# The softmax tile is turned in place in two buffers, and weight splits, later norms and the passage to the MLP are placed anew

## The chip, the cores and the metric

One Trainium2 chip, of which the kernel uses one core. The metric is the device time of one execution in microseconds (us), taken as the median of several runs. A profiled execution gives a trace beside it.

## The reference

Four sequences of 512 tokens and width 512, in fp32. A first layer adds to each token a vector that depends only on the sequence, normalises, and adds the input. The second is a transformer block with an adaptive norm; nearly all the work lies there, and is:

```python
ada = (timestep_embed @ ada_w + ada_b)[:, None, :]
shift1, scale1, gate1, shift2, scale2, gate2 = jnp.split(ada, 6, axis=-1)
x1 = _ln(x) * (1.0 + scale1) + shift1
qkv = (x1 @ qkv_w + qkv_b).reshape(Bc, Tc, 3, H, DH)      # 16 heads of 128
attn = softmax(einsum('bthd,bshd->bhts', q, k) * DH ** -0.5)
attn_out = einsum('bhts,bshd->bthd', attn, v).reshape(Bc, Tc, INNER)
x = x + gate1 * (attn_out @ out_w + out_b)
x2 = _ln(x) * (1.0 + scale2) + shift2
h = gelu(x2 @ ffn_w1 + ffn_b1)                            # width 2048
x = x + gate2 * (h @ ffn_w2 + ffn_b2)
```

## The kernel before, in words

**Precision.** Every large product is made of three matmuls: each operand is split into a high part (the engine's fp32r type) and a low part (what the high part lacks), and high x high, high x low and low x high are summed in PSUM. So each tensor that a product reads needs two more operations: a cast (`hi`, on ACT) and a subtraction (`lo` or `low_part`, on DVE or POOL). Weights are split by POOL, in four pieces of a cast (L646) and a subtraction (L648) each: `split_pieces` reads the SBUF buffer `raw`, into which SP loads one 1 MB weight at a time, and writes `W`, which has four places named MQ, MK, MV, MO.

**Order.** 64 heads are numbered n = 0..63: four groups g of four heads, and in a group the four batches b, so that n = 16 g + 4 b + h. `pe_order` writes the whole order of TensorE's tiles out by hand, and each other engine walks the same list, with further work hung behind named tiles by the tables `ACT_EXTRA` and `DVE_EXTRA`. The step of one head is `K` and `Q` (12 matmuls each), `D` of head n-4 (probabilities x V, 12), `S` (scores, four tiles t of 3). After each fourth head come a clump of `V` (48) and `Y` (output projection of an earlier batch, 48). `X` are tiles in which TensorE transposes the normalised input of a batch. The MLP has tiles `H` (first product, tile j of 512 columns) and `Z` (second). All other tiles than S and H rotate through four PSUM banks: a tile can begin when DVE has read the tile four before it.

**The way of a head's softmax.** DVE takes the row maximum of each score tile (L1035), ACT the exponential into `prob` (L835, three slots of 128 x 512), DVE the reciprocal of the sum (`inv`, L1040), POOL multiplies (`normalise`, L699), DVE transposes 32 x 32 blocks out of `prob` into the one buffer `X` (`turn`, L1047). SP then stores `X` to `p_mid` in HBM (`send_out`, four DMAs) and reads it back as `rawT` one head later (`bring_back`, four DMAs, each after the low part of the same tile of the head before). ACT casts it to `probT` (`cut`, L842), POOL takes the low part (L704), and four heads later `D` uses it. `turn` 0 of a head waits until all four stores of the head before have landed, since there is one `X`:

```python
if t == 0 and n:
    dve.wait_ge(p_stored, 16 * TT * n)
```

**Stage 0 and the passage.** In the first group, DVE makes the norm of batches 1 to 3 between the heads (`sum`, `aff`, `mom`, `hat0`), and in the last group the norm after the attention (`res`, `hat1`; POOL adds in `add_xx`, SP loads the kept input with `load_x_back`). At the end of attention POOL splits the MLP's first weights (w1, w2) into places of `W` that are no longer read, and the MLP's H and Z tiles are interleaved with the last D and Y.

## Time and profile before

| | us |
|---|---|
| three runs, median (lowest to highest) | 1675.48 (1672.11 to 1676.61) |
| the profiled execution | 1673.39 |
| its span, first to last instruction | 1671.7 |
| PE busy | 1514.1 (91%) |
| PE weight loads busy | 1200.0 (72%) |
| DVE, POOL, ACT busy | 888.8, 756.7, 568.2 |

Busy PE is not PE at its peak: matmuls overlap, and the granted clock falls to half in some places. A matmul of this kernel (128x128 by 128x512) takes 226.7 ns in a stretch that is full and at full clock: from 1383.03 us to the end of the Z tiles, 48 of them take 10.88 us. So a stage is read by counting its matmuls: what it is longer than that count times 226.7 ns is lost, to waits or to a low clock.

### The profile page before, as it was taken

What the parts mean: (1) busy time and instruction counts of PE and PEld (TensorE: products, weight loads), DVE (VectorE), ACT (ScalarE), POOL (GpSimd) and SP (SyncE); (2) the same over time, 40 slices, a digit from 0 to 9 for tenths busy, and PEclk for the clock granted to TensorE, in tenths of its full rate; (3) what the DMA queues carried; (4) which work ended last, traced back from release to release, by engine and by line L of the source; (5) the groups of instructions that cost most, each with busy time, mean ns of one, the idle gap of its engine ahead of it and who ended that gap; (6) DMA issues with size and microseconds to landing.
All of it is one profiled execution on the core that took longest, in us unless ns stands there. A gap on an engine that the chain in (4) does not pass through costs nothing.

```text
span 1671.7 us, 18130 instructions
## 1 busy us (share of the span) xinstructions
PE 1514.1 (91%) x6414; PEld 1200.0 (72%) x6414; DVE 888.8 (53%) x1585; ACT 568.2 (34%) x1166; POOL 756.7 (45%) x791
## 2 busy tenths in 40 slices
...
GB/s 337 133 83 162 204 163 147 157 221 173 214 113 161 159 149 225 152 172 153 119 210 147 203 194 115 197 116 240 78 176 232 43 209 289 127 126 126 101 113 102
DMA packets 218379, 273.34 MB, mean 164 GB/s; under 512 B 12704, under 2 KB 143840, under 8 KB 215208
## 3 DMA queue, kind: packets, MB, share of 16 engines
...
## 4 chain that ended last, share of the span: by engine, by line
PE 48%; DVE 16%; DMA 12%; POOL 10%; SPq 5%; ACT 4%; issue 3%; DVEq 0%; POOLq 0%
PE ps_m L1159 35%; PE ps_s L1159 11%; DMA p_mid<-X 11%; POOL probT L704 4%; SPq L432 4%; DVE X L1047 4%; POOL prob L699 3%; DVE QK L994 2%; DVE neg_max L1035 2%; ACT prob L835 1%; POOL W L648 1%; DVE stats L923 1%; ACT QK L794 1%; DVE raw L871 1%; DVE acc L957 1%
## 5 line engine op out<-in xcount | busy, mean ns | idle before, releaser
L704 POOL TENSOR_TENSOR probT<-rawT,probT 128x512 fp32r<-128x512 f32 x256 | 332.5, 1301 | 336.9 <-ACT probT L842 336.2
L1159 PE MATMUL ps_m<-xT,W 128*128 128x512 f32 x1536 | 365.0, 393 | 9.1 <-DVE xT L992 9.1
L1159 PEld LDWEIGHTS ps_m<-xT,W 128*128 128x128 f32 x1536 | 291.7, 190 | 72.9 <-DVE xT L992 11.8
L1047 DVE STREAM_TRANSPOSE X<-prob 128x512 f32<-128x512 f32 x256 | 179.5, 701 | 178.3 <-DMA p_mid<-X 145.8
L835 ACT ACTIVATE prob<-ps_s,neg_max 128x512 f32<-128x512 f32 x256 | 176.6, 690 | 254.0 <-DVE neg_max L1035 253.5
L699 POOL TENSOR_SCALAR prob<-prob,row_inv 128x512 f32<-128x512 f32 x256 | 178.2, 696 | 160.9 <-DVE row_inv L1040 159.7
L1159 PE MATMUL ps_s<-QK 128*128 128x512 f32 x768 | 204.4, 412 | 25.3 <-DVE QK L994 25.2
L1159 PE MATMUL ps_m<-probT,V 128*128 128x512 f32 x768 | 196.4, 399 | 32.2 <-POOL probT L704 31.1
L1159 PEld LDWEIGHTS ps_s<-QK 128*128 128x128 f32 x768 | 147.7, 197 | 71.5 <-DVE QK L994 40.8
L1159 PE MATMUL ps_m<-W,xT 128*128 128x512 f32 x768 | 183.3, 399 | 14.6 <-POOL W L648 14.6
L1159 PEld LDWEIGHTS ps_m<-probT,V 128*128 128x128 f32 x768 | 142.7, 190 | 74.5 <-POOL probT L704 39.7
L1159 PEld LDWEIGHTS ps_m<-W,xT 128*128 128x128 f32 x768 | 148.2, 193 | 47.3 <-issue 15.8
L1159 PE MATMUL ps_m<-W,O 128*128 128x512 f32 x768 | 177.0, 389 | 1.7 <-DVE V L992 1.7
L1159 PE MATMUL ps_s<-xT,W 128*128 128x512 f32 x768 | 176.8, 389 | 0.0
L1159 PEld LDWEIGHTS ps_m<-W,O 128*128 128x128 f32 x768 | 143.9, 188 | 32.7 <-DVE V L992 2.9
L1035 DVE TENSOR_REDUCE neg_max<-ps_s 128x1 f32<-128x512 f32 x256 | 166.6, 671 | 0.7 <-PE ps_s L1159 0.5
L1159 PEld LDWEIGHTS ps_s<-xT,W 128*128 128x128 f32 x768 | 144.1, 188 | 29.9
L794 ACT ACTIVATE QK<-ps_m,cols 128x512 fp32r<-128x512 f32 x128 | 83.8, 685 | 223.0 <-PE ps_m L1159 223.0
L842 ACT CAST probT<-rawT 128x512 fp32r<-128x512 f32 x256 | 150.5, 614 | 19.1 <-DMA rawT<-p_mid 18.8
L994 DVE SCALAR_TENSOR_TENSOR QK<-ps_m,cols,QK 128x512 fp32r<-128x512 f32 x128 | 94.7, 740 | 102.4 <-ACT QK L794 102.2
L851 ACT ACTIVATE X<-ps_s,cols 128x512 f32<-128x512 f32 x64 | 44.2, 690 | 267.4 <-PE ps_s L1159 267.4
L646 POOL TENSOR_SCALAR W<-raw 128x512 fp32r<-128x512 f32 x96 | 63.5, 662 | 155.6 <-DMA raw<-in_L_cond_ffn_w 132.5
...
## 6 DMA issues: line engine op xcount, KB each, us to landing
p_mid<-X SPq DMA_DIRECT2D x256, 256.0 KB, 4.6
rawT<-p_mid SPq DMA_DIRECT2D x256, 256.0 KB, 4.4
...
raw<-in_L_cond_qkv_w SPq DMA_DIRECT2D x12, 1024.0 KB, 6.8
raw<-in_L_cond_ffn_w SPq DMA_DIRECT2D x8, 1024.0 KB, 8.5
acc<-in_x SPq DMA_DIRECT2D x4, 1024.0 KB, 8.0
ada_raw<-in_L_cond_ada_w SPq DMA_DIRECT2D x4, 1024.0 KB, 11.3
```

The source lines that it names most:

```text
L432: sp.dma_start(p_mid[n % SLOTS_D, :, :, q, :].rearrange("s k e -> k s e"), x_out[SQ * q:SQ * q + SQ]).then_inc(p_stored, 16)
L646: nc.gpsimd.tensor_scalar(hi, src, 1.0, 1.0, ALU.mult, ALU.mult).then_inc(w_hi, 1)
L699: nc.gpsimd.tensor_scalar(prob[:, at % SLOTS_P, :], prob[:, at % SLOTS_P, :], row_inv[:, t:t + 1], 1.0, ALU.mult, ALU.mult).then_inc(norm_ ...
L704: nc.gpsimd.tensor_tensor(probT[:, LO, j, :], rawT[:, j, :], f(probT[:, HI, j, :]), ALU.subtract).then_inc(c_lo, 1)
L794: nc.scalar.activation(dst, bank, ACT.Identity, bias=bias).then_inc(hi_done, 1)
L835: nc.scalar.activation(prob[:, at % SLOTS_P, :], ps_s[:, t, :], ACT.Exp, bias=neg_max[:, t:t + 1], accum_out=row_sum[:, t:t + 1]).then_inc ...
L842: nc.scalar.copy(probT[:, HI, j, :], rawT[:, j, :]).then_inc(c_hi, 1)
L851: nc.scalar.activation(x4[:, j, :], four[j], ACT.Gelu, bias=cols[:, 3 * H + 4 * (n // B) + j:3 * H + 4 * (n // B) + j + 1]) \
L994: v.scalar_tensor_tensor(out=dst, in0=bank, scalar=bias, in1=f(hi_part), op0=ALU.add, op1=ALU.subtract).then_inc(m_free, 1)
L1035: v.tensor_reduce(neg_max[:, t:t + 1], ps_s[:, t, :], axis=AX_X, op=ALU.max, negate=True).then_inc(max_done, 1)
L1047: v.transpose(x_turned[:, :, t, :], prob[:, at % SLOTS_P, :].rearrange("p (s c) -> p s c", c=SQ)) \
L1159: last = mm(out_ap, stationary(a, k), moving(c, k), start=(k == 0 and n == 0), stop=(k == last_k - 1 and n == len(PAIRS) - 1))
```

## The change

`X` goes. `prob` becomes two buffers, each with all four tiles of one head: ACT writes the exponential in the places that the turned tile will have (16 runs of 32 elements), POOL normalises and DVE turns there in place. The wait moves: not `turn` 0 but the first exponential of head n waits, on ACT, for the stores of head n-2. `inv` and `turn` stand one place later in DVE's order. The split of MV is spread over the steps m = 0..3 of a group (before: all four pieces at m = 3), and the last pieces of MV and MO stand ahead of a step's normalisation. Sums of batch 1 are made by POOL; sums, affine steps and hats of batches 2 and 3 hang behind `O` and `V` tiles; the `X` tiles of a later batch stand between `Y` tiles. At the passage w1 goes to MQ and w2 to MV; both loads come earlier, POOL splits w1 ahead of the last head's normalisation, `res` and `hat1` of all batches have other places, and the kept input of batch 2 is loaded into `raw`. To fit, two padding tensors and half of a DMA scratch go.

```diff
             y, vv = clump_tiles(n)
-            steps += vv + y
             if g == 0 and b < B - 1:
-                steps += x(0, b + 1)
+                steps += vv + y[:2] + x(0, b + 1, 0, 2) + y[2:3] + x(0, b + 1, 2, 4) + y[3:]
+            else:
+                steps += vv + y
...
         return [("H", u, j) for j in range(j0, j1)]

...
     steps += x(1, 1) + d(NH - 4) + hh(0, 0, 2) + d(NH - 3) + hh(0, 2, 4) + d(NH - 2) + z(0, 0, 2) + d(NH - 1) + z(0, 2, 4)
-    steps += hh(1, 0, 2) + [("Y", G - 1, B - 1, i) for i in range(TT)] + hh(1, 2, 4)
-    steps += z(1, 0, 2) + x(1, 2) + z(1, 2, 4) + hh(2) + z(2, 0, 2) + x(1, 3) + z(2, 2, 4) + hh(3)
+    steps += hh(1) + [("Y", G - 1, B - 1, i) for i in range(TT)] + x(1, 2)
+    steps += z(1, 0, 2) + hh(2) + z(1, 2, 4) + x(1, 3) + z(2) + hh(3)
     for u in range(3, B * JG):
...
     return steps

...
     _next = clump_tiles(_n)[1][:2] if clump(_n) else (("K", _n + 1), ("Q", _n + 1))
-    put(DVE_EXTRA, ("S", _n, 1), ("inv", _n, 0))
-    put(DVE_EXTRA, ("S", _n, 2), ("inv", _n, 1), ("turn", _n, 0))
-    put(DVE_EXTRA, ("S", _n, 3), ("inv", _n, 2), ("turn", _n, 1))
-    put(DVE_EXTRA, _next[0], ("inv", _n, 3), ("turn", _n, 2))
+    put(DVE_EXTRA, ("S", _n, 2), ("inv", _n, 0))
+    put(DVE_EXTRA, ("S", _n, 3), ("inv", _n, 1), ("turn", _n, 0), ("inv", _n, 2))
+    put(DVE_EXTRA, _next[0], ("inv", _n, 3), ("turn", _n, 1), ("turn", _n, 2))
     put(DVE_EXTRA, _next[1], ("turn", _n, 3))
...

...
-put_stage0(1, [("V", 0, 0, 0), ("V", 0, 0, 1), ("Q", 0), ("V", 0, 0, 2)],
-           [("K", 1), ("Q", 1), ("V", 0, 0, 3), ("K", 2)], [("Q", 2)] * 4)
+put_stage0(1, [("V", 0, 0, 1)] * 4, [("V", 0, 0, 2)] * 2 + [("V", 0, 0, 3)] * 2, [("S", 2, 3)] * 4)
 for _b in (2, 3):
...
     _y, _v = clump_tiles(_n - 1)
-    put_stage0(_b, [("K", _n - 4), ("Q", _n - 4), ("K", _n - 3), ("Q", _n - 3)],
-               _v[1:] + _y[:1], [_y[1], _y[1], _y[2], _y[2]])
-for _b in (0, 1):
-    _n = NH - SLOTS + HG * (_b + 1)
-    _y, _ = clump_tiles(_n + 3)
+    put_stage0(_b, [("O", _n - 8)] * 2 + [("O", _n - 7)] * 2, [("O", _n - 6), ("O", _n - 5), _v[0], _v[1]],
+               [_v[2], _v[2], _v[3], _v[3]])
+RES_AT = [clump_tiles(NH - 9)[0], clump_tiles(NH - 5)[0], [("O", NH - 4), ("H", 0, 1), ("O", NH - 3), ("H", 0, 3)],
+          [("Y", G - 1, B - 1, i) for i in range(TT)]]
+HAT1_AT = [[("O", NH - 10)] * 2 + [("O", NH - 9)] * 2, [("V", G - 1, B - 1, i) for i in range(TT)],
+           [("Z", 0, 2)] * 2 + [("Z", 0, 3)] * 2, [("H", 2, i) for i in range(TT)]]
+for _b in range(B):
     for _i in range(TT):
-        put(DVE_EXTRA, _y[_i], ("res", _b, _i))
-        put(DVE_EXTRA, (("K", _n + 5), ("Q", _n + 5), ("K", _n + 6), ("Q", _n + 6))[_i], ("hat1", _b, _i))
-for _i in range(TT):
-    put(DVE_EXTRA, ("H", 1, _i), ("res", 2, _i))
-    put(DVE_EXTRA, ("Z", 1, _i // 2), ("hat1", 2, _i))
-    put(DVE_EXTRA, (("Z", 1, 2), ("Z", 1, 3), ("H", 2, 0), ("H", 2, 1))[_i], ("res", 3, _i))
-    put(DVE_EXTRA, ("Z", 2, _i // 2), ("hat1", 3, _i))
+        put(DVE_EXTRA, RES_AT[_b][_i], ("res", _b, _i))
+        put(DVE_EXTRA, HAT1_AT[_b][_i], ("hat1", _b, _i))
...
 def build(nc, x, cond, rms_w, Wk, Wo, gamma, beta, ada_w, ada_b, qkv_w, qkv_b, out_w, out_b,

...
         acc = sb("acc", [P, B * TT, D])
-        sb("gap_before_w", [P, 88])
         W = sb("W", [P, 4, 2, 4, 512], F32R)
         raw = sb("raw", [P, 4, 512])
-        X = sb("X", [P, TT * S])
-        prob = sb("prob", [P, SLOTS_P, S])
+        prob = sb("prob", [P, 2, TT * S])
         wide = sb("wide", [P, 2, D])
...
         ident = sb("ident", [P, P])

...
             return ap.bitcast(F32)
+
+        def prob_tile(n, t):
+
+            return prob[:, n % 2].rearrange("p (s i c) -> p s i c", s=S // SQ, i=TT)[:, :, t, :]
+
+        def by_block(ap):
+            return ap.rearrange("p (s c) -> p s c", c=SQ)
...
         x_loaded = [sem(f"x_loaded{b}") for b in range(B)]

...
-        FFN_AT = [(MV, MQ), (MK, MO), (MV, MQ), (MK, MO)]
+        FFN_AT = [(MQ, MV), (MK, MO), (MQ, MV), (MK, MO)]
...
         R_MLP = 4 * G

...
         def x_back_buf(b):
-            return raw if b < 2 else rawT
+            return raw if b < 3 else rawT
...

...
                     sp.dma_start(p_mid[n % SLOTS_D, :, :, q, :].rearrange("s k e -> k s e"),
-                                 x_out[SQ * q:SQ * q + SQ]).then_inc(p_stored, 16)
+                                 prob[SQ * q:SQ * q + SQ, n % 2].rearrange("p (s e) -> p s e", s=S // SQ)).then_inc(p_stored[n % 2], 16)
...
-                sp.wait_ge(p_stored, 16 * TT * (n + 1))
+                sp.wait_ge(p_stored[n % 2], 16 * TT * (n // 2 + 1))
                 for j in range(TT):
...
                         sp.wait_ge(c_lo, TT * (n - 1) + j + 1)

...
                     store_xx(1)
-                if n == NH - 1:
-                    sp.wait_ge(xx_stored, 32)
-                    load_raw(w1_v[0], R_MLP)
-
             for n in range(1, NH):
...
                 others(n)

...
                     load_x_back(0)
+                if n == NH - 2:
+                    sp.wait_ge(xx_stored, 32)
+                    load_raw(w1_v[0], R_MLP)
+                if n == NH - 1:
+                    load_raw(w2_v[0], R_MLP + 1)
             send_out(NH - 1)
-            bring_back(NH - 2)
             store_xT(1, 0)
             init_acc(0, ffn_b2)
-            bring_back(NH - 1)
             sp.wait_ge(res_done, TT * 2)
             load_gate(3, 2)
-            load_raw(w2_v[0], R_MLP + 1)
+            sp.wait_ge(raw_free, R_MLP + 2)
+            load_x_back(2)
+            bring_back(NH - 2)
             store_xT(1, 1)
             init_acc(1, ffn_b2)
+            bring_back(NH - 1)
             sp.wait_ge(c_lo, TT * NH)
-            load_x_back(2)
+            load_x_back(3)
             store_xx(2)
             sp.wait_ge(xx_stored, 48)
-            load_x_back(3)
+            load_raw(w1_v[1], R_MLP + 2)
             store_xT(1, 2)
...
             store_xx(3)
-            load_raw(w1_v[1], R_MLP + 2)
             sp.wait_ge(xT_stored[0], 64)
...

...
                 if m == 3 and g:
-                    split_pieces(MV, MV, 4 * g + 2)
+                    split_pieces(MV, MV, 4 * g + 2, range(3, 4))
+                if m == 7 and g:
+                    split_pieces(MO, MO, 4 * g + 3, range(3, 4))
+                if n in (7, 11):
+                    add_beta(b + 1, range(3, 4))
+                if n == NH - 1:
+                    used("Q", n)
+                    split_pieces(MQ, FFN_AT[0][0], R_MLP)
                 for t in range(TT):
...
                         low_part(n - LAG + 1, t)

...
                     split_pieces(MQ, MQ, 4 * g + 5, scale=SCALE)
-                if 4 <= m < 8 and g:
+                if m < 3 and g:
+                    split_pieces(MV, MV, 4 * g + 2, range(m, m + 1))
+                if 4 <= m < 7 and g:
                     if m == 4:
...
                     split_pieces(MO, MO, 4 * g + 3, range(m - 4, m - 3))

...
                     used("V", G - 1, B - 1, TT - 1)
-                    split_pieces(MQ, MV, R_MLP)
+                    split_pieces(MO, FFN_AT[0][1], R_MLP + 1)
             for n in range(NH - LAG + 1, NH):
...
                     low_part(n, j)
-                if n == NH - 2:
-                    used("Q", NH - 1)
-                    split_pieces(MO, MQ, R_MLP + 1)
             for b in (2, 3):
+                inverse_std(2 * B + b)
                 add_xx(b)
-                inverse_std(2 * B + b)
             for jg in range(1, JG):
...
                     used("Z", 0, TT - 1)

...
                     act.wait_ge(max_done, at + 1)
-                    if at >= SLOTS_P:
-                        act.wait_ge(turned, at + 1 - SLOTS_P)
-                    nc.scalar.activation(prob[:, at % SLOTS_P, :], ps_s[:, t, :], ACT.Exp, bias=neg_max[:, t:t + 1],
+                    if n > 1 and t == 0:
+                        act.wait_ge(p_stored[n % 2], 16 * TT * (n // 2))
+                    nc.scalar.activation(prob_tile(n, t), by_block(ps_s[:, t, :]), ACT.Exp, bias=neg_max[:, t:t + 1],
                                          accum_out=row_sum[:, t:t + 1]).then_inc(exp_done, 1)
...
                     j = tile[2]

...
                     dve.wait_ge(norm_done, at + 1)
-                    if t == 0 and n:
-                        dve.wait_ge(p_stored, 16 * TT * n)
-                    v.transpose(x_turned[:, :, t, :], prob[:, at % SLOTS_P, :].rearrange("p (s c) -> p s c", c=SQ)) \
-                        .then_inc(turned, 1)
+                    v.transpose(prob_tile(n, t), prob_tile(n, t)).then_inc(turned, 1)
                 elif kind == "H":
...
                     at = 4 * n + j

```

On DVE, one head in the middle of a group before, from the low part of O (L994) to the last turn (L1047) of that head; L1035 is the maximum, L1040 the reciprocal:

```order
L994 SCALAR_TENSOR_TENSOR O<-ps_m,cols,O 128x512
L1035 TENSOR_REDUCE neg_max<-ps_s 128x1 x2
L1040 RECIPROCAL row_inv<-row_sum 128x1
L1035 TENSOR_REDUCE neg_max<-ps_s 128x1
L1040 RECIPROCAL row_inv<-row_sum 128x1
L1047 STREAM_TRANSPOSE X<-prob 128x16x32
L1035 TENSOR_REDUCE neg_max<-ps_s 128x1
L1040 RECIPROCAL row_inv<-row_sum 128x1
L1047 STREAM_TRANSPOSE X<-prob 128x16x32
L994 SCALAR_TENSOR_TENSOR QK<-ps_m,cols,QK 128x512
L1040 RECIPROCAL row_inv<-row_sum 128x1
L1047 STREAM_TRANSPOSE X<-prob 128x16x32
```

And the same place in the change (here the low parts are L1006, the maximum L1047, the reciprocal L1052 and the turn L1057):

```order
L1006 SCALAR_TENSOR_TENSOR O<-ps_m,cols,O 128x512
L1047 TENSOR_REDUCE neg_max<-ps_s 128x1 x3
L1052 RECIPROCAL row_inv<-row_sum 128x1
L1047 TENSOR_REDUCE neg_max<-ps_s 128x1
L1052 RECIPROCAL row_inv<-row_sum 128x1
L1057 STREAM_TRANSPOSE prob<-prob 128x16x32
L1052 RECIPROCAL row_inv<-row_sum 128x1
L1006 SCALAR_TENSOR_TENSOR QK<-ps_m,cols,QK 128x512
L1052 RECIPROCAL row_inv<-row_sum 128x1
L1057 STREAM_TRANSPOSE prob<-prob 128x16x32 x2
L1006 SCALAR_TENSOR_TENSOR QK<-ps_m,cols,QK 128x512
L1057 STREAM_TRANSPOSE prob<-prob 128x16x32
```

All four maxima now stand ahead of the first turn, and one turn stands ahead of K's low part (the first QK row), not two.

On POOL, the end of the last head before: the last normalisation (L699), then the four pieces of w1, then low parts of two heads (L704), then w2's first piece:

```order
L704 TENSOR_TENSOR probT<-rawT,probT 128x512
L699 TENSOR_SCALAR prob<-prob,row_inv 128x512
L646 TENSOR_SCALAR W<-raw 128x4x128
L648 TENSOR_TENSOR W<-raw,W 128x4x128
...
L704 TENSOR_TENSOR probT<-rawT,probT 128x512 x8
L646 TENSOR_SCALAR W<-raw 128x512
L648 TENSOR_TENSOR W<-raw,W 128x512
```

And in the change, from the last piece of w1 on, with the low parts now in L710 and the normalisation in L705 (the row pair L710, L705 stands four times):

```order
L646 TENSOR_SCALAR W<-raw 128x4x128
L648 TENSOR_TENSOR W<-raw,W 128x4x128
L710 TENSOR_TENSOR probT<-rawT,probT 128x512
L705 TENSOR_SCALAR prob<-prob,row_inv 128x16x32
...
L646 TENSOR_SCALAR W<-raw 128x512
L648 TENSOR_TENSOR W<-raw,W 128x512
...
L710 TENSOR_TENSOR probT<-rawT,probT 128x512 x12
```

The split of w1 has moved ahead of the last head's four normalisations, and that of w2 ahead of the low parts of the last three heads.

On SP, behind the store of the last head, before (L398 and L410 store xT and load a bias, L425 is a gate, L406 loads w2, L417 the kept input):

```order
L441 DMA rawT<-p_mid 128x512 x4
L398 DMA xT_mid<-xT 128x4096
L410 DMA acc<-in_L_cond_ffn_b 128x512 x4
L441 DMA rawT<-p_mid 128x512 x4
L425 DMA wide<-ada_mid 128x512
L406 DMA raw<-in_L_cond_ffn_w 128x4x512
```

And in the change (L405 loads w2, L431 is the last head's store):

```order
L405 DMA raw<-in_L_cond_ffn_w 128x4x512
L431 DMA p_mid<-prob 32x16x128 x4
L397 DMA xT_mid<-xT 128x4096
L409 DMA acc<-in_L_cond_ffn_b 128x512 x4
L424 DMA wide<-ada_mid 128x512
L416 DMA raw<-x_mid 32x4x512 x4
L440 DMA rawT<-p_mid 128x512 x4
```

The load of w2 has moved ahead of the last head's store; the kept input of batch 2 now goes to `raw`, behind w2's split, and ahead of the last two heads' read back.

## Rows read from the trace of the kernel before

**Rows 1.** Windows by stage: length, busy by engine (instructions), granted clock, DMA share, GB/s

```profile
77.21:394.55 317.34, 270.56 (x1113) 213.70 (x1113) 199.59 (x380) 127.84 (x269) 149.74 (x161) 0.91 0.65 166
394.55:674.17 279.62, 267.32 (x1154) 215.95 (x1152) 142.65 (x272) 118.65 (x256) 156.93 (x164) 0.99 0.65 166
674.17:951.83 277.66, 267.49 (x1154) 215.97 (x1152) 142.43 (x272) 118.86 (x256) 156.75 (x165) 0.99 0.66 167
951.83:1249.74 297.91, 275.05 (x1169) 220.84 (x1168) 169.93 (x316) 123.81 (x264) 161.67 (x166) 0.97 0.62 160
1249.74:1383.03 133.29, 100.14 (x434) 81.62 (x432) 61.92 (x96) 34.05 (x53) 44.32 (x40) 0.88 0.51 156
1383.03:1671.70 288.67, 283.04 (x1249) 234.05 (x1247) 126.47 (x189) 35.88 (x52) 42.08 (x40) 1.00 0.42 141
```

**Rows 2.** Waits of PE over the span: total us, times, longest

```profile
PE ps_m L1159 <- POOL W L648: 34.9, 4, 20.4
PE ps_m L1159 <- POOL probT L704: 31.1, 24, 5.8
PE ps_s L1159 <- DVE QK L994: 25.2, 10, 3.1
PE ps_m L1159 <- DVE xT L992: 10.8, 8, 3.7
```

**Rows 3.** Timeline of PE: start, us, what; in brackets idle before it, releaser

```profile
155.58 3.90 PE L1159 MATMUL ps_m<-probT,V 128*128 128x512 f32 x9 [5.79 <-POOL probT L704]
...
241.96 8.23 PE L1159 MATMUL ps_m<-xT,W 128*128 128x512 f32 x24 [3.53 <-DVE xT L992]
...
690.49 2.88 PE L1159 MATMUL ps_m<-probT,V 128*128 128x512 f32 x12
...
716.35 0.96 PE L1159 MATMUL ps_m<-probT,V 128*128 128x512 f32 x3 [1.17 <-POOL probT L704]
...
725.17 12.73 PE L1159 MATMUL ps_m<-W,xT 128*128 128x512 f32 x48 [4.85 <-POOL W L648]
...
1292.24 7.13 PE L1159 MATMUL ps_m<-W 128*128 128x512 f32 x24 [20.38 <-POOL W L648]
```

**Rows 4.** Groups of instructions: busy, mean ns of one, idle before them and releasers

```profile
L704 POOL TENSOR_TENSOR probT<-rawT,probT 128x512 fp32r<-128x512 f32 x256 | 332.5, 1301 | 336.9 <-ACT probT L842 336.2 <-POOL W L648 0.7
L1047 DVE STREAM_TRANSPOSE X<-prob 128x512 f32<-128x512 f32 x256 | 179.5, 701 | 178.3 <-DMA p_mid<-X 145.8 <-POOL prob L699 30.8
L699 POOL TENSOR_SCALAR prob<-prob,row_inv 128x512 f32<-128x512 f32 x256 | 178.2, 696 | 160.9 <-DVE row_inv L1040 159.7 <-POOL W L648 0.6
L648 POOL TENSOR_TENSOR W<-raw,W 128x512 fp32r<-128x512 f32 x96 | 125.6, 1308 | 8.0
```

**Rows 5.** Timeline of DVE

```profile
103.73 0.71 DVE L1047 STREAM_TRANSPOSE X<-prob 128x512 f32<-128x512 f32 x1 [4.88 <-POOL prob L699]
...
658.00 0.71 DVE L1047 STREAM_TRANSPOSE X<-prob 128x512 f32<-128x512 f32 x1 [4.00 <-DMA p_mid<-X]
...
1118.31 1.40 DVE L976 TENSOR_SCALAR acc<-acc,mean_var,rstd 128x512 f32<-128x512 f32 x1 [3.92 <-POOL raw L679]
```

**Rows 6.** Timeline of POOL

```profile
683.80 1.29 POOL L704 TENSOR_TENSOR probT<-rawT,probT 128x512 fp32r<-128x512 f32 x1 [8.15 <-ACT probT L842]
685.71 0.69 POOL L699 TENSOR_SCALAR prob<-prob,row_inv 128x512 f32<-128x512 f32 x1 [0.62 <-DVE row_inv L1040]
```

**Rows 7.** DMA issues: count, KB each, median us from issue to landing

```profile
p_mid<-X SPq DMA_DIRECT2D x256, 256.0 KB, 4.6
rawT<-p_mid SPq DMA_DIRECT2D x256, 256.0 KB, 4.4
raw<-in_L_cond_ffn_w SPq DMA_DIRECT2D x8, 1024.0 KB, 8.5
raw<-x_mid SPq DMA_DIRECT2D x8, 256.0 KB, 6.4
xx_mid<-raw SPq DMA_DIRECT2D x2, 1024.0 KB, 7.6
```

62 lines of the change are left out of this document (33 added, 29 removed).

## The prediction

> **What bounds the kernel now.** I read the windows by stage first, with the count of matmuls in each, since a full stretch takes 226.7 ns for one (the last stage: 1248 of them fill 282.9 us of its 288.7, and the rest is the way out) [rows 1]. The other stages, less their matmuls at that pace and some 0.12 us for each small transpose, lose: group 0 (77 to 395 us) 71.6 us of 317.3; groups 1 and 2 (395 to 952) 279.6 + 277.7 - 2 x 261.2 = 35; group 3 (952 to 1250) 34.8 of 297.9; the passage to the MLP (1250 to 1383) 40.5 of 133.3. Together 182 us. PE sets the time, and all that can be won before the MLP is this 182; the MLP has nothing to give.
>
> The table of PE's waits says for what it stands: weights that POOL splits (34.9 us in 4 waits), low parts of probT (31.1 in 24), low parts of QK on DVE (25.2 in 10), the xT tiles (10.8) [rows 2]. Their sum is 102; most of the other 80 is matmuls at the lower of the two clocks (1.2 instead of 2.4 GHz), as the granted clock of 0.91 and 0.88 in two stages [rows 1] and the rows behind a wait show: after 4.85 us of waiting, 48 matmuls took 12.73 us where 10.88 is full pace, so the wait cost 6.7 in all [rows 3].
>
> Then the lines: DVE's turns stood idle 178.3 us, 145.8 of them until the stores of `X` had landed [rows 4]. DVE is in order: at 658.00 it had waited 4.00 us with that turn at its head [rows 5], and the maximum of the last score tile, and by it the last exponential and normalisation, stood behind. This is how the third and fourth head of a clump come to wait for probT, as at 716.35 [rows 3]: a head's round through `X` (four turns spaced by POOL, about 6 us, four issues, a landing of 4.6 us [rows 7]) takes 12 to 12.5 us, a head's matmuls 48 x 0.2267 = 10.88, and the 21.8 us of V and Y let it catch up after each fourth head.
>
> **The change, part by part.**
>
> *Two buffers.* The wait on head n-1's stores becomes a wait of ACT's first exponential on head n-2's. A turn 3 ends about 8.5 us into the next head's step, its stores issue in 3.5 and land 4.6 after the last; that is 27.3 us after the head's K began, and the exponential of head n+2 comes at about 32. So it is covered by 4 to 5 us; without that cover ACT, and with it the casts of K, Q, O and probT queued behind, would stand. What is late next is the loop over probT: D(n-1) ends, ACT casts, POOL takes four low parts with four normalisations between (1.30 + 0.70 each [rows 4]), D(n) reads the fourth. In a head without a store wait the first low part began at 683.80, the first normalisation waited 0.62 us for its reciprocal [rows 6], the fourth low part was done near 691.6, and D, begun at 690.49 [rows 3], wanted it at 692.5: 1.0 us to spare. The change takes the first reciprocal behind the third maximum, 0.34 later, and leaves some 0.6. So I expect heads 2 and 3 to run as 0 and 1 do now, and put 1.5 us a clump for what slips through.
>
> *In place, in runs of 32.* No row shows ACT writing or POOL reading and writing such runs. From below nothing: turns write `X` in these runs already at 0.70 us, and POOL's weight pieces in runs of 128 take what whole ones do (both kinds are in the 1.31 of L648 [rows 4]). From above I know only the whole instruction again, 0.70 more. I take nothing, as the nearest rows say, and keep the upper end as a rival. The Trainium skill ("Vector Engine (DVE) Microarchitecture Reference", 5.2) has it that on DVE hops between runs of two or more adjacent words are free; no run here shows DVE reading in such runs.
>
> *Splits.* A split is 0.66 + 1.31, near 1.95 us a piece. All four of MV ahead of head 3's low parts cost the wait of 4.85, three times, 6.5 each with the clock. Spread, POOL has 4 x 1.94 + 1.95 = 9.7 of 10.88 us in those steps, and only one piece is left for the step in question; I take 0.5 us for it. Groups 1 and 2: 35 - 8 x 1.5 = **23** won, these splits within it. From group 3 comes also the end of DVE's waits with `hat1` at its head until POOL has added (3.92 us at 1118.31 [rows 5]; K's and Q's low parts were queued behind), now hung where the sum is long there; the two hats behind an O delay the maxima by about 1.4, of which 0.8 shows, once. 34.8 lost less 4 x 2.3: **25.5** won.
>
> *Group 0.* In steps 0 to 3 little goes: POOL adds the beta of batch 1 (4 x 1.27) after DVE's moments as before, so the first turn still waits (4.88 us at 103.73 [rows 5]) with K's and Q's low parts of head 1 behind it, only 1.6 us earlier; affine steps of 2.4 us each on DVE go on delaying the maxima. Walking DVE through them brings the end of D(0) (155.58, after 5.79 of waiting [rows 3]) forward by about **6**. In steps 4 and 5, and 8 and 9, two sums with moments (3.2 us) now stand ahead of the maxima: the loop above is then late by 3.2 - 0.6 and some 2 where one affine step stands there, 7.6 a batch, which takes the place of present stalls of that size. But the X tiles between Y tiles end the 4.5 us before the transposes and the 3.53 before K (241.96, whose 24 then take 8.23 instead of 5.44 [rows 3]). 7, 6 and 8 for the three clumps, with the last having no sums at all: **27** won with the 6.
>
> *The passage.* Time t = 0 where Q of head 63 ends. At full pace D, S, V, Y take to 27.2 and the rest to Z of the third unit another 92.8: 120. Now it is 160.8, of which 20.38 is z(0) waiting for w2 [rows 3]. Now the other way: w1's load needs `raw`, whose store of batch 1 (7.6 us [rows 7]) is issued behind head 61's stores, at about -3.5, and lands at 4; the load (8.5 [rows 7]) lands at 13. POOL has done head 62 at about 2 and then waits for it, with the whole of head 63's normalisation queued behind; it splits to 21 and normalises at 23. DVE stands with turn 0 at its head from about 8, V's low parts behind it, and PE wants the first V bank for Y at 16.3 and gets it at 24.4: 8 us, with the clock near **10**. Then w2's load waits for the read back of head 61, which waits for low parts that POOL has only now made: it lands near 38 and is split by 46, in time for z(0). But the input of batch 2 may enter `raw` only then, and lands 6.4 later [rows 7], near 54, while `res` of batch 2 stands in DVE's queue behind O of head 60, at 45, and H's casts behind it: z(0) waits about **7** at 60, 8.5 with the clock. The later half (H, Y, X, Z in wider order, no waits for `hat1`) I take as full pace plus 3.5. Sum 120 + 10 + 8.5 + 3.5 = 142: **19** won.
>
> Sum: 23 + 25.5 + 27 + 19 = 94.5. The profiled execution took 1673.4 (span 1671.7 and 1.7 around it), 2 under the median of the runs; 1673.4 - 94.5 = 1579, against the median **1580**.
>
> **The rivals.**
>
> A. The next round binds: low part, issue, landing of rawT (4.4 us [rows 7]), cast. By my walk a fourth tile lands 0.7 us before ACT wants it; SP issues 3.5 + 1.45 + 3.9 us of DMAs in each 10.88. If with denser heads landings take 1.5 us longer, ACT stands in its queue and three heads of a clump lose about 1 each: some 36 over groups 1 to 3, of which 18 is counted: 1605. For it: rawT is one buffer. Against: heads 0 and 1 run full with the same DMAs.
>
> B. The passage's new waits don't come (w1 there sooner, or V's banks free): 1580 - 18 = 1562. For it: only one load is measured at 9 us. Against: POOL and DVE are in order.
>
> C. The other side: runs of 32 are dear on POOL. With x more for a normalisation, the fourth low part is 3x later, of which 0.6 is spare; over some 60 heads 60 (3x - 0.6) passes the 94 won at x = 0.72: slower from a doubled 0.70 on. At exactly the doubling it is 1580 + 90 = 1670, at 1.0 it is 1724. Against it the weight pieces. The Trainium skill ("GPSIMD Engine Reference", 7) warns of many small read commands, about 102 cycles each; were each run one command, 16 x 102 cycles would add an estimated 1.36 us and the kernel would end near 1790. The split pieces with runs of 128, no dearer than whole ones, speak against that.
>
> D. Group 0 gains nothing, since DVE is its bound whatever the order: 1580 + 27 = 1607. For it: DVE is busy 199.6 of 317 us [rows 1], and denser in steps 0 to 3; against: 317 is far from 200.
>
> **How the numbers follow.** The forecast, 1565 to 1600, 0.52; A 0.18; B 0.12; C 0.08, of which 0.06 above the present time; D 0.06; little moved at all, 0.04. From 1550 to 1625 are the forecast, A, B's middle and D, some 0.83. No change is told from within 0.3%, 5 us: faster 0.91, same 0.03, slower 0.06.
>
> **What would show it.** Right: no turn waits for a store, the waits on probT in groups 1 to 3 fall from 31 us to under 12, no wait of 4.8 for a weight, a clump there takes 66 to 68 us; at the last head POOL waits about 10 us for w1 and PE some 8 for a V bank, then some 7 for the casts of H; the last stage stays at 288. Wrong: a normalisation or exponential of more than 0.8 us, ACT idle on stores, the fourth cast waiting for rawT in every head, or matmuls of another pace than 226.7 ns (the tensors lie at other addresses, of which no row says anything; I take none).

## The result and the profile after

The changed kernel takes **1605.27 us** (median; the kernel before 1675.45): a ratio of 0.9585, 95% interval 0.956 to 0.9609. 70 us were won, 94.5 were forecast. The time lies above the forecast's own band of 1565 to 1600, and inside the wider range of 1550 to 1625, which takes in the rivals A and D. The profiled execution took 1602.59, its span 1600.8.

The windows by stage of the changed kernel (length, busy by engine with instructions, granted clock, DMA share, GB/s), with the bounds of [rows 1]: K of heads 16, 32 and 48, the end of the last group, the start of the last stage. (The first window begins at X(0,0) here, 3.4 us ahead of K of head 0, where that of [rows 1] begins at K.)

```profile
77.26:382.58 305.32, 273.06 (x1128) 215.19 (x1129) 207.78 (x377) 128.79 (x272) 159.79 (x168) 0.94 0.60 173
382.58:648.12 265.54, 265.16 (x1153) 216.10 (x1152) 145.59 (x272) 118.39 (x256) 157.20 (x164) 1.00 0.62 175
648.12:913.67 265.55, 265.15 (x1153) 216.09 (x1152) 145.62 (x272) 118.38 (x256) 157.22 (x164) 1.00 0.63 175
913.67:1190.73 277.06, 269.88 (x1170) 218.93 (x1168) 171.81 (x316) 123.49 (x264) 162.21 (x168) 0.99 0.63 177
1190.73:1305.29 114.56, 99.55 (x434) 79.36 (x432) 63.05 (x96) 34.27 (x53) 41.92 (x37) 0.94 0.55 185
1305.29:1600.80 295.51, 289.94 (x1249) 234.34 (x1247) 124.99 (x189) 35.80 (x52) 41.09 (x40) 1.00 0.40 131
```

Groups 1 and 2 are full: PE is busy 265.16 of 265.54 us at the full clock. Yet the prediction had 261.2 us for a full group. And the last stage, in which no wait changed, grew from 288.67 us [rows 1] to 295.51. In groups 1 and 2 the waits went as planned, but some matmuls became dearer. PE's waits over the span (total us, times, longest):

```profile
PE ps_m L1168 <- POOL probT L710: 21.8, 18, 4.5
...
PE ps_m L1176 <- DVE raw L988: 12.0, 3, 4.0
...
PE ps_s L1168 <- DVE QK L1006: 3.2, 2, 2.0
...
PE ps_m L1168 <- POOL W L648: 1.2, 3, 0.4
```

Against [rows 2], weights fell from 34.9 us to 1.2, QK from 25.2 to 3.2, probT from 31.1 to 21.8; what is left of probT lies in group 0 (16.8) and the passage (3.6), but for 1.4. The groups of instructions that answer to [rows 4] (busy, mean ns of one, idle before and releaser), and behind them ACT's exponential in the kernel before:

```profile
L1057 DVE STREAM_TRANSPOSE prob<-prob 128x512 f32<-128x512 f32 x256 | 179.4, 702 | 71.3 <-POOL prob L705 68.8
L705 POOL TENSOR_SCALAR prob<-prob,row_inv 128x512 f32<-128x512 f32 x256 | 178.5, 698 | 89.9 <-DVE row_inv L1052 89.2
L847 ACT ACTIVATE prob<-ps_s,neg_max 128x512 f32<-128x512 f32 x256 | 175.1, 690 | 77.6 <-DVE neg_max L1047 77.6
```

```profile
L835 ACT ACTIVATE prob<-ps_s,neg_max 128x512 f32<-128x512 f32 x256 | 176.6, 690 | 254.0 <-DVE neg_max L1035 253.5
```

The runs of 32 cost nothing: 698 ns on POOL against 696 [rows 4], 690 on ACT as before, 702 on DVE, which now reads such runs too, against 701. No turn waits for a store, and no exponential does. PE's timeline shows the two kinds of loss, waits in brackets and pace by the distance of two starts:

```profile
150.38 4.80 PE L1168 MATMUL ps_m<-probT,V 128*128 128x512 f32 x12 [4.46 <-POOL probT L710]
...
223.03 1.94 PE L1176 MATMUL ps_m<-ident,raw 128*128 128x128 f32 x8 [4.05 <-DVE raw L988]
...
1149.82 5.66 PE L1168 MATMUL ps_m<-xT,W 128*128 128x512 f32 x24
1155.31 2.88 PE L1168 MATMUL ps_m<-probT,V 128*128 128x512 f32 x12
...
1160.75 11.36 PE L1168 MATMUL ps_m<-W,xT 128*128 128x512 f32 x48
1177.47 13.42 PE L1168 MATMUL ps_m<-W,O 128*128 128x512 f32 x48 [5.36 <-DVE V L1004]
...
1226.49 7.20 PE L1168 MATMUL ps_m<-W 128*128 128x512 f32 x24 [6.76 <-issue]
...
1236.29 5.62 PE L1168 MATMUL ps_m<-W 128*128 128x512 f32 x24
1241.74 11.17 PE L1168 MATMUL ps_s<-xT,W 128*128 128x512 f32 x48
...
1285.61 5.76 PE L1168 MATMUL ps_m<-W,V 128*128 128x512 f32 x24
1291.20 1.91 PE L1176 MATMUL ps_m<-ident,acc 128*128 128x128 f32 x16
...
1338.48 11.36 PE L1168 MATMUL ps_s<-xT,W 128*128 128x512 f32 x48
...
1360.88 11.17 PE L1168 MATMUL ps_s<-xT,W 128*128 128x512 f32 x48
```

The profiled spans, 1671.7 and 1600.8, differ by 70.9 us: to K of head 16 12.0 won, groups 1 and 2 26.2, from there to the end of Q of head 63 (at 1222.17 before, 1155.31 after) 28.7, the passage from that end 10.9, the last stage 6.8 lost.

### The profile page after: what moved, and what is told of

It is laid out like the page before. It is cut to its first block, busy times and chain, and to the rows that moved or that the text cites. A ratio compares the mean times of both kernels' runs of the same rounds, so it can differ in the third digit from the quotient of the medians.

```text
span 1600.8 us, 17872 instructions
## 1 busy us (share of the span) xinstructions
PE 1511.1 (94%) x6414; PEld 1195.4 (75%) x6414; DVE 905.5 (57%) x1581; ACT 566.2 (35%) x1166; POOL 762.8 (48%) x795
## 4 chain that ended last, share of the span: by engine, by line
PE 74%; DVE 11%; POOL 7%; DMA 3%; ACT 2%; SPq 2%; issue 2%; DVEq 0%; POOLq 0%
PE ps_m L1168 55%; PE ps_s L1168 18%; POOL probT L710 3%; POOL prob L705 2%; DVE neg_max L1047 1%; DVE stats L935 1%; DVE acc L969 1%; DVE raw L883 1%; POOL W L648 1%; DMA raw<-x_mid 1%; DVE raw L966 1%; SPq L409 1%; PE ps_m L1176 1%; DMA rawT<-p_mid 1%; DMA raw<-in_L_cond_ffn_w 1%
## 5 line engine op out<-in xcount | busy, mean ns | idle before, releaser
L710 POOL TENSOR_TENSOR probT<-rawT,probT 128x512 fp32r<-128x512 f32 x256 | 333.8, 1306 | 351.1 <-ACT probT L854 349.9
L705 POOL TENSOR_SCALAR prob<-prob,row_inv 128x512 f32<-128x512 f32 x256 | 178.5, 698 | 89.9 <-DVE row_inv L1052 89.2
L1057 DVE STREAM_TRANSPOSE prob<-prob 128x512 f32<-128x512 f32 x256 | 179.4, 702 | 71.3 <-POOL prob L705 68.8
L1168 PE MATMUL ps_m<-probT,V 128*128 128x512 f32 x768 | 196.9, 402 | 22.7 <-POOL probT L710 21.8
L1168 PE MATMUL ps_s<-QK 128*128 128x512 f32 x768 | 190.5, 398 | 3.2 <-DVE QK L1006 3.2
L1168 PE MATMUL ps_m<-W,O 128*128 128x512 f32 x768 | 187.1, 401 | 5.4 <-DVE V L1004 5.4
L806 ACT ACTIVATE QK<-ps_m,cols 128x512 fp32r<-128x512 f32 x128 | 87.4, 693 | 265.5 <-PE ps_m L1168 265.5
L1168 PEld LDWEIGHTS ps_m<-W,xT 128*128 128x128 f32 x768 | 143.6, 187 | 37.3 <-issue 2.4
L1006 DVE SCALAR_TENSOR_TENSOR QK<-ps_m,cols,QK 128x512 fp32r<-128x512 f32 x128 | 95.5, 746 | 119.9 <-ACT QK L806 119.9
L1047 DVE TENSOR_REDUCE neg_max<-ps_s 128x1 f32<-128x512 f32 x256 | 162.2, 678 | 0.2
L854 ACT CAST probT<-rawT 128x512 fp32r<-128x512 f32 x256 | 150.8, 614 | 18.5 <-DMA rawT<-p_mid 18.1
L863 ACT ACTIVATE prob<-ps_s,cols 128x512 f32<-128x512 f32 x64 | 43.9, 688 | 269.2 <-PE ps_s L1168 269.2
## 6 DMA issues: line engine op xcount, KB each, us to landing
ada_raw<-in_L_cond_ada_w SPq DMA_DIRECT2D x4, 1024.0 KB, 10.9
```

Source lines behind the costliest of these rows:

```text
L705: nc.gpsimd.tensor_scalar(prob_tile(n, t), prob_tile(n, t), row_inv[:, t:t + 1], 1.0, ALU.mult, ALU.mult).then_inc(norm_done, 1)
L710: nc.gpsimd.tensor_tensor(probT[:, LO, j, :], rawT[:, j, :], f(probT[:, HI, j, :]), ALU.subtract).then_inc(c_lo, 1)
L806: nc.scalar.activation(dst, bank, ACT.Identity, bias=bias).then_inc(hi_done, 1)
L854: nc.scalar.copy(probT[:, HI, j, :], rawT[:, j, :]).then_inc(c_hi, 1)
L863: nc.scalar.activation(x4[:, j, :], four[j], ACT.Gelu, bias=cols[:, 3 * H + 4 * (n // B) + j:3 * H + 4 * (n // B) + j + 1]) \
L1006: v.scalar_tensor_tensor(out=dst, in0=bank, scalar=bias, in1=f(hi_part), op0=ALU.add, op1=ALU.subtract).then_inc(m_free, 1)
```

## The experiments

**The pace.** In four kernels W lies elsewhere, and no engine's order changes. In three of them small tensors (`cols`, `rstd` and the like) are declared ahead of W instead of behind it; in the fourth the gaps of the kernel before are changed. `raw`, `prob`, `wide`, `proj` and `ident`, declared behind W, move with it; of the operands of the products only W moves.

```diff
+        cols = sb("cols", [P, 64])
+        rstd = sb("rstd", [P, TT])
+        minus_half = sb("minus_half", [P, TT])
         W = sb("W", [P, 4, 2, 4, 512], F32R)
...
-        cols = sb("cols", [P, 64])
...
-        rstd = sb("rstd", [P, TT])
-        minus_half = sb("minus_half", [P, TT])
```

> The changed kernel with three small tensors declared ahead of W instead of behind it, so that W begins 320 bytes later and its distance to xT is again a multiple of 512 bytes, as in the kernel before; nothing else moves on any engine. Theory A (the pace of the products that read W is set by the distance between the addresses of their two operands): V, Y and Z fall from 233.3 to 226.7 ns a step, K, Q and H from 229 to 231 to 226.7, 1536 x 6.67 ns + 1536 x 2.5 ns + 1248 x 6.5 ns or about 22 us less, so 1578 to 1585 us. Rival B (the steps are longer because other engines now use the memory at other times): the steps stay at 233.3 ns and the time at 1600 to 1608 us.

Measured: 1588.68 us (five runs, 1582.7 to 1593.31), ratio to before 0.9502 [0.9486, 0.9518], 16.6 us less than the changed kernel by the medians and 19.8 by the spans of the profiled executions, of which this one is the fastest of its five. Its windows of groups 1 and 2 and of the last stage, and one V:

```profile
383.51:645.30 261.79, 261.37 (x1153) 216.14 (x1152) 145.38 (x272) 118.65 (x256) 157.34 (x165) 1.00 0.66 177
645.30:907.10 261.80, 261.38 (x1154) 216.14 (x1153) 145.41 (x272) 118.43 (x256) 156.94 (x165) 1.00 0.66 177
...
1292.33:1581.00 288.67, 283.04 (x1249) 234.05 (x1247) 126.51 (x189) 35.88 (x52) 42.68 (x40) 1.00 0.40 134
```

```profile
1151.16 11.04 PE L1168 MATMUL ps_m<-W,xT 128*128 128x512 f32 x48
```

The same instructions, nearly the same waits, and 226.7 ns again (11.04 for the row of 48, 0.32 less than 11.36): a group is 3.75 us shorter, and the last stage is 288.67 as before the change. Theory A holds by the pace. The median lies 4 us above its bound; runs of this kernel differ by 10 us, most likely in the passage (below).

> The kernel before with the gap ahead of W cut from 88 to 8 floats and the gap ahead of xT widened from 56 to 136, so that W alone begins 320 bytes sooner and stands to xT as in the changed kernel (320 bytes over a multiple of 512). Theory A: V, Y and Z take 233.3 ns a step and the MLP grows by 6 to 8 us; of the rest some is covered by waits, so 1688 to 1698 us. Rival B: 226.7 ns a step and 1672 to 1677 us.

```diff
-        sb("gap_before_w", [P, 88])
+        sb("gap_before_w", [P, 8])
...
-        sb("gap_before_x", [P, 56])
+        sb("gap_before_x", [P, 136])
```

Measured: 1689.45 us, ratio 1.0092 [1.0077, 1.0106]. V and Y take 11.20 us from start to start:

```profile
1158.44 11.36 PE L1159 MATMUL ps_m<-W,xT 128*128 128x512 f32 x48
1169.64 11.36 PE L1159 MATMUL ps_m<-W,O 128*128 128x512 f32 x48
1180.84 4.37 PE L1159 MATMUL ps_m<-xT,W 128*128 128x512 f32 x18
```

The 15.6 us lost are the same term made alone, in a kernel in which only addresses changed. Its H all take 11.00 us for 48, at the same 320 bytes.

> The changed kernel with two small tensors ahead of W: the distance of W to xT is 256 bytes over a multiple of 512. By theory A in the form that only the remainder by 128 or 256 counts, the full pace is back: 226.7 ns and 1578 to 1585 us. In the form that the remainder by 512 counts, V, Y and Z stay above 226.7 ns and the time between 1585 and 1608 us. Rival B: no difference from the changed kernel, 1600 to 1608 us.

> The changed kernel with four small tensors ahead of W: the distance of W to xT is 128 bytes over a multiple of 512. If only the remainder by 128 counts, full pace and 1578 to 1585 us; if that by 256 or 512 counts, V, Y and Z stay above 226.7 ns and the time between 1585 and 1608 us. Rival B: 1600 to 1608 us.

Measured: 1589.73 us (ratio 0.9488 [0.9464, 0.9511]) at 256 and 1611.94 (0.9634 [0.9613, 0.9654]) at 128. A V and the Y behind it, first at 256, then at 128 in the second fence:

```profile
559.40 11.04 PE L1168 MATMUL ps_m<-W,xT 128*128 128x512 f32 x48
570.28 11.04 PE L1168 MATMUL ps_m<-W,O 128*128 128x512 f32 x48
```

```profile
564.97 11.36 PE L1168 MATMUL ps_m<-W,xT 128*128 128x512 f32 x48
576.17 11.36 PE L1168 MATMUL ps_m<-W,O 128*128 128x512 f32 x48
```

Distances of 0 and 256 over a multiple of 512 run at 226.7, 320 and 128 at 233.3: of the four, the two that are multiples of 256 are full. The pace decides this, not the times: 1589.73 lies above the range stated for the full pace (1585) and 1611.94 above every range stated for 128. At 128 K and Q are dearer too: the 24 of K and Q that begin at 520.76 take 5.60 us to D's start at 526.36, 233.3 each, where 320 has 228.8. So 128 is slower than 320 by 6.7 us. No other remainder was tried.

**The clumps.** First the store wait alone is put back:

```diff
                     dve.wait_ge(norm_done, at + 1)
+                    if t == 0 and n:
+                        dve.wait_ge(p_stored[(n - 1) % 2], 16 * TT * ((n - 1) // 2 + 1))
```

> The changed kernel, in which DVE's first turn of each head again waits until the last head's four stores to p_mid have landed, as before the change (the second buffer then serves nothing). My theory: the wait of DVE comes back (145.8 us in all before), the row maxima and roundings behind it come late in every clump, and the heads lose what the prediction's 23 + 25.5 less the splits' share had put there: 25 to 45 us more, 1630 to 1650 us. Rival: the turn now stands behind the fourth row maximum and so comes later by itself, the wait is short and under cover: at most 5 us, 1600 to 1612 us.

Measured: 1605.54 us, ratio 0.9589 [0.9568, 0.961]: nothing. DVE's waits show that the wait is there,

```profile
DVE prob L1059 <- DMA p_mid<-prob: 84.9, 38, 3.3
```

and groups 1 and 2 take 265.6 us each all the same. My theory fell. The first turn now stands behind the fourth row maximum, so its wait holds nothing that PE needs soon. The square of wait and place needs two more runs, with reciprocals and turns at their places before the change, without and with the wait:

```diff
-    put(DVE_EXTRA, ("S", _n, 2), ("inv", _n, 0))
-    put(DVE_EXTRA, ("S", _n, 3), ("inv", _n, 1), ("turn", _n, 0), ("inv", _n, 2))
-    put(DVE_EXTRA, _next[0], ("inv", _n, 3), ("turn", _n, 1), ("turn", _n, 2))
+    put(DVE_EXTRA, ("S", _n, 1), ("inv", _n, 0))
+    put(DVE_EXTRA, ("S", _n, 2), ("inv", _n, 1), ("turn", _n, 0))
+    put(DVE_EXTRA, ("S", _n, 3), ("inv", _n, 2), ("turn", _n, 1))
+    put(DVE_EXTRA, _next[0], ("inv", _n, 3), ("turn", _n, 2))
```

> The changed kernel with DVE's reciprocals and turns of each head in the queue where they stood before the change (the first turn behind the third row maximum, ahead of the fourth), and with two buffers, so without a wait on stores. The run with the waits alone cost nothing, so one of two things removed the clumps' losses: the place of the turns or the second buffer. If the place alone: the first turn now holds the fourth maximum back only by POOL's normalisation, 1 us or less, yet heads 2 and 3 of a clump lose again some 2 us: 1615 to 1640 us. If either of the two is enough: the second buffer covers it, 1600 to 1612 us.

> The same with the wait of the first turn on the last head's stores as well, so that DVE's queue stands as before the change. If wait and place are harmful only together: the fourth maximum stands behind a wait of up to 4 us, the clumps lose 1.5 to 2.9 us each as before, 25 to 45 us over 15 clumps: 1625 to 1650 us. Rival: what cost time before was neither, but the three slots of prob, whose fourth exponential waited for the first turn: then still 1600 to 1612 us.

Measured: 1606.05 us (0.9586 [0.9563, 0.9609]) without the wait, 1621.69 (0.9687 [0.9662, 0.9712]) with it, which lies between the two ranges stated: the loss is there, and smaller than the 25 to 45 us expected. In the last run DVE stands with the turn at its head, and the maximum follows; then PE waits in the fourth head of the clump:

```profile
480.92 0.71 DVE L1060 STREAM_TRANSPOSE prob<-prob 128x512 f32<-128x512 f32 x1 [1.65 <-DMA p_mid<-prob]
481.55 0.65 DVE L1048 TENSOR_REDUCE neg_max<-ps_s 128x1 f32<-128x512 f32 x1
```

```profile
497.41 0.97 PE L1171 MATMUL ps_m<-probT,V 128*128 128x512 f32 x3 [1.27 <-POOL probT L711]
```

That clump takes 68.08 us (455.52 to 523.60) where the same clump of the changed kernel takes 66.15. So the wait harms only together with its place ahead of the maximum; either the second buffer or the later place removes the harm, 16 us.

The weight splits at their old places:

```diff
                 if m == 3 and g:
-                    split_pieces(MV, MV, 4 * g + 2, range(3, 4))
-                if m == 7 and g:
-                    split_pieces(MO, MO, 4 * g + 3, range(3, 4))
+                    split_pieces(MV, MV, 4 * g + 2)
...
-                if m < 3 and g:
-                    split_pieces(MV, MV, 4 * g + 2, range(m, m + 1))
-                if 4 <= m < 7 and g:
+                if 4 <= m < 8 and g:
```

> The changed kernel with the splits of the MV and MO weights at their places before the change (all four pieces of MV ahead of the fourth head's normalisations in a group, MO's from the fifth to the eighth head). My theory: V's first tile waits for the split again, 4.85 us before in each of groups 1 to 3, and POOL's four splits of 7.6 us hold the normalisations and low parts behind them: 12 to 20 us more, 1617 to 1627 us. Rival: with the turns' wait gone POOL has room for the splits where they stood: at most 3 us more.

Measured: 1623.33 us, 0.97 [0.9684, 0.9715], 18.1 us more than the changed kernel. PE's first V in a group waits again:

```profile
702.13 13.91 PE L1164 MATMUL ps_m<-W,xT 128*128 128x512 f32 x48 [4.28 <-POOL W L648]
```

It waits 4.28 us in each of the groups 1 to 3 (12.8 in all), and its 48 then take 12.82, 13.75 and 12.73 us to the next start instead of 11.20: 18.5 together. The splits' term stands.

**Where time was left.** From here on the base is the kernel with W 320 bytes later. POOL's work is moved behind the first batch's hats:

```diff
             inverse_std(0)
+            inverse_std(1)
+            pool.wait_ge(hat_done, TT)
             split_pieces(MQ, MQ, 2, range(1, 4), scale=SCALE)
-            inverse_std(1)
```

> The changed kernel with W 320 bytes later (as in the run before, 1588.7 us) in which POOL splits the pieces 1 to 3 of MQ, makes the four sums of the second batch and splits MO only after DVE has made the four hats of the first batch. Theory: DVE's steps on batch 0 take 1.39, 0.98 and 1.42 us instead of 0.75, 0.75 and 0.5 because POOL works beside them, X(0,0) comes 5 to 6.5 us sooner, and the group ends 3 to 6 us sooner: 1582 to 1586 us. Rival: the steps are slow for another reason, or the second head then waits for MQ's split and V's steps for the sums: no gain, 1587 to 1591 us.

Measured: 1581.24 us, 0.9445 [0.9427, 0.9463], 7.4 less. DVE's rows of the changed kernel, and behind them those of this one:

```profile
60.00 1.39 DVE L966 SCALAR_TENSOR_TENSOR prob<-prob,mean_var,wide 128x512 f32<-128x512 f32 x1
61.43 0.98 DVE L969 SCALAR_TENSOR_TENSOR acc<-prob,rstd,acc 128x512 f32<-128x512 f32 x1
62.44 0.69 DVE L935 BATCH_NORM_STATS2 stats<-acc 128x6 f32<-128x512 f32 x1
...
71.43 5.69 DVE L988 TENSOR_SCALAR prob<-acc,mean_var,rstd 128x512 f32<-128x512 f32 x4 [1.07 <-POOL rstd L667]
```

```profile
63.25 0.75 DVE L967 SCALAR_TENSOR_TENSOR prob<-prob,mean_var,wide 128x512 f32<-128x512 f32 x1
64.04 0.75 DVE L970 SCALAR_TENSOR_TENSOR acc<-prob,rstd,acc 128x512 f32<-128x512 f32 x1
64.94 0.69 DVE L936 BATCH_NORM_STATS2 stats<-acc 128x6 f32<-128x512 f32 x1
...
67.26 1.92 DVE L989 TENSOR_SCALAR prob<-acc,mean_var,rstd 128x512 f32<-128x512 f32 x4 [1.06 <-POOL rstd L667]
```

The four hats take 1.92 us instead of 5.69 (5.68 in the base) and X(0,0) begins at 69.32, in the base at 75.85.

Two steps of the passage:

```diff
-                if n == NH - 1:
-                    used("Q", n)
-                    split_pieces(MQ, FFN_AT[0][0], R_MLP)
                 for t in range(TT):
...
                 if n == NH - 1:
+                    used("Q", n)
+                    split_pieces(MQ, FFN_AT[0][0], R_MLP)
                     used("V", G - 1, B - 1, TT - 1)
...
-          [("O", NH - 4), ("H", 0, 1), ("O", NH - 3), ("H", 0, 3)],
+          [("Z", 0, 0), ("Z", 0, 1), ("Z", 0, 2), ("Z", 0, 3)],
...
-           [("Z", 0, 2)] * 2 + [("Z", 0, 3)] * 2,
+           [("H", 1, 3)] * 4,
```

> The changed kernel with W 320 bytes later (1588.7 us) and two steps of the passage placed otherwise: POOL splits the first MLP weight behind the last head's normalisations instead of ahead of them, and DVE makes the residual sums of batch 2 behind the four tiles of Z(0) instead of between the heads 60 to 61 and H(0), with the hats behind H(1). Theory: V's bank no longer waits behind the last head's first turn (5.4 us of PE's wait) and Z(0) no longer waits for roundings that stand behind a load (6.8 us): 8 to 12 us less, 1577 to 1581 us. Rival: w2's load and split, and the third batch's transposes, come so much later that their waits take it back: 1585 to 1592 us.

Measured: 1580.74 us, 0.9444 [0.943, 0.9458], 7.9 less, and the five runs lie within 1.4 us, where those of the base lay within 10.6. Y no longer waits and Z(0) waits 0.35, but D of heads 62 and 63 wait 5.98 and 3.60 us for low parts, in the base 3.68 and nothing:

```profile
1164.30 11.04 PE L1167 MATMUL ps_m<-W,O 128*128 128x512 f32 x48
...
1201.81 5.11 PE L1167 MATMUL ps_m<-probT,V 128*128 128x512 f32 x12 [5.98 <-POOL probT L710]
1207.27 5.70 PE L1167 MATMUL ps_m<-W 128*128 128x512 f32 x24 [0.35 <-issue]
```

POOL was done with w2's split at 1183.5, made the low parts of head 61 and then stood 11.05 us for the cast of head 62. By the order of SP's instructions that head's read back is issued behind a wait for this split; moving it wasn't tried. The profiled passages of this kernel and of its base differ by 3.0 us only (143.6 and 146.6 from the end of the last Q): the base's profile caught its shortest run. What varies there seems to be w1's load: in the base POOL waited 6.75 us for it and PE 5.6 for V's banks, in the like kernel at 256 it was 10.22 and 10.9, in a span 8.3 us longer.

> The kernel with W 320 bytes later (1588.7 us), with POOL's work behind the first hats (1581.2 us by itself) and the passage's two moves (1580.7 us by itself). They stand 1000 us apart, so the gains should add: 7.5 + 8, 1571 to 1576 us. Rival: what POOL gains at the start is lost before the passage: 1579 to 1583 us.

Measured: 1574.94 us, 0.941 [0.9387, 0.9433]: the gains add. This is the fastest kernel of the study.

```diff
-        steps += v(0) + v(1) if n == 0 else v(n + 1) if n < HG - 1 else x(0, 1)
+        steps += v(0) + v(1) if n == 0 else v(n + 1) if n < HG - 1 else []
         steps += s(n)
+    steps += x(0, 1)
...
-                steps += vv + y[:2] + x(0, b + 1, 0, 2) + y[2:3] + x(0, b + 1, 2, 4) + y[3:]
+                steps += vv + y + x(0, b + 1)
```

> The last kernel with the transposes of X for the batches 1 to 3 later in PE's order: those of batch 1 behind the fourth head's score tiles, those of 2 and 3 behind all four Y tiles. PE stood 3.9, 4.1 and 4.1 us before them for the hats. Theory: those waits go and come back in part as waits for the xT tiles before the first K (1.7 us each); D(0), which waits 3.2 us for low parts queued behind the fourth head's normalisations, gains besides: 8 to 12 us less than the last, 1560 to 1567 us. Rival: K waits for the whole round of its four tiles, what is won before X is lost behind it: 1570 to 1576 us.

Measured: 1577.39 us, 0.9419 [0.9395, 0.9442]. The rival holds, though 1.4 us above its range: the transposes of the later batches don't wait, but the score tiles ahead of them and K behind them do.

```profile
127.36 1.22 PE L1169 MATMUL ps_s<-QK 128*128 128x512 f32 x2 [4.54 <-DVE QK L1007]
...
139.65 0.93 PE L1169 MATMUL ps_m<-xT,W 128*128 128x512 f32 x3 [3.99 <-DVE xT L1005]
```

## Why the prediction was right in its range and 25 us off

**The step that failed** is its last sentence, "matmuls of another pace than 226.7 ns (the tensors lie at other addresses, of which no row says anything; I take none)". The moved addresses cost 16.6 us by the medians, 19.8 by the spans. By rows it is 1536 matmuls of V and Y by 6.67 ns, 10.2, as many of K and Q by 2.1, 3.2, and 6.8 in the last stage: 20.2. By stages of the two spans it is 3.75 in each of groups 1 and 2, 5.4 in group 3, 1.0 in the passage and 6.8 in the last stage, less 0.9 that group 0 lost. The Trainium skill says ("SBUF — State Buffer", "Who interferes with whom") that TensorE never waits on anyone at SBUF and that its two read ports are independent. The runs above differ from the second half: the pace of a matmul hung on the distance of its two operands (226.7 ns at 0 and 256 bytes over a multiple of 512, 233.3 at 128 and 320 with W moving). Whoever takes the skill's sentence and the rows of before alone comes to a term of nothing, as I did.

Without that term, in the kernel with W 320 bytes later, the span of its fastest run is 90.7 us below that of before (the median 85.2), where 94.5 were forecast. But the sum was nearer than its terms, which missed both ways, and that they cancel is luck:

- *Groups 1 and 2*: forecast 23, measured 33.7 (523.59 us instead of 557.28). Nothing slips through; the 1.5 us a clump are not seen. (The sign that waits on probT in groups 1 to 3 fall "from 31 us" misread [rows 2]: 31.1 is the whole span, those three groups had 16.7, and 1.4 is left.) *From K of head 48 to the last Q*: forecast 25.5, measured 31.7; there I had left 2.3 a clump.
- The mechanism behind these two terms was told with one part too many. I gave the clumps to the second buffer. The square of runs (1605.3, 1605.5, 1606.1, 1621.7) shows 16 us for the buffer or the later turn, either being enough, and the splits 18.1. In groups 1 and 2 the early, waiting turns cost 5.5 us a group and the late splits 5.9. A group of the kernel before, at the changed kernel's pace, would stand 16 to 18 above it; so some 5 a group are named by neither run; the three slots of prob, or both old things at once, may be behind them. No run undid both, and this stays open.
- *Group 0*: forecast 27, measured 12.0 in the changed kernel and 11.0 with W moved. The 6 to D(0) came nearly (155.58 to 150.38), though X(0,0) began 3.4 us later, 1.3 of it in hats beside POOL's sums (5.69 us, 4.39 before). Behind D(0) the 21 for three clumps were mis-sized. The first, given 7, won 4.9. The last, given 8, had only 4.2 to lose: 69.49 us from K of head 12 to that of head 16 before, 65.28 when full. The second gave nothing (83.10 before, 84.60 after): PE still stands 4.05 us before X for hats, and D, where two sums stand ahead of the maxima, waits some 0.95 us a tile.
- *The passage*: forecast 19, measured 10.9, or 14.3 with W moved. Both new waits came where they were put. POOL waited for w1, and with it DVE's turn, and PE for the V bank 5.36 us (8 forecast); DVE waited for the input of batch 2, and Z(0) 6.76 (7 forecast). The rows of POOL, then of DVE, in the changed kernel:

```profile
1166.10 0.62 POOL L646 TENSOR_SCALAR W<-raw 128x512 fp32r<-128x512 f32 x1 [8.87 <-DMA raw<-in_L_cond_ffn_w]
```

```profile
1176.07 0.71 DVE L1057 STREAM_TRANSPOSE prob<-prob 128x512 f32<-128x512 f32 x1 [13.57 <-POOL prob L705]
...
1211.19 0.69 DVE L979 TENSOR_TENSOR acc<-acc,wide 128x512 f32<-128x512 f32 x1 [13.13 <-DMA raw<-x_mid]
```

**The rivals.** A (1605) gives the measured time by luck, for a reason that isn't there: no head of groups 1 and 2 waits. B is refuted by the two waits just shown, C by the 698 ns. D (1607) came half true: 12 of 27. Against the forecast, group 0 and the passage lose what groups 1 to 3 win but for 4 us; the pace, whose 17 to 20 us no case held, is the rest of the miss.
